# Output bias added by GpSimd, row maxima in two stages and new instruction orders in a gated attention and expert block

**Profiler page.** One profiled execution on the slowest core, in us unless ns is written; L12 is line 12 of the kernel. 1 busy time (PEld: TensorE's weight loads), 2 busy tenths in 40 slices (PEclk: granted clock), 3 DMA queues, 4 the chain that ended last, 5 costly groups with the idle time before them and its releaser, 6 DMA issues.

```text
span 120.7 us, 2176 instructions
## 1 busy us (share of the span) xinstructions
PE 110.9 (92%) x704; PEld 90.8 (75%) x704; DVE 101.0 (84%) x319; ACT 58.3 (48%) x128; POOL 12.9 (11%) x24
## 2 busy tenths in 40 slices
PE   4999998899979979797999989999999999999990
PEld 4999996488857858476999766676788788888870
DVE  5789969999579899888777869889799889799872
ACT  4957686988991137018452201202555534455421
POOL 6011000800035080800000000000000000000000
PEclk9999999999999999999999999999999999999999
DMA  3799500000000000000001399732819985640004
GB/s 94 209 245 426 214 5 0 0 3 0 0 0 5 0 0 0 0 8 0 0 0 27 125 280 303 227 111 97 249 24 278 304 253 176 203 148 31 0 30 144
DMA packets 6903, 12.74 MB, mean 106 GB/s; under 512 B 813, under 2 KB 2349, under 8 KB 6638
## 3 DMA queue, kind: packets, MB, share of 16 engines
q1 hardware_dynamic: 6894, 12.63, 32.7%
HBM read 11.97 MB, written 0.66 MB: 105 GB/s over the span
## 4 chain that ended last, share of the span: by engine, by line
PE 81%; DVE 7%; ACT 5%; issue 4%; POOL 0%; DVEq 0%; POOLq 0%
PE bank L705 11%; PE bank L707 11%; PE bank L706 11%; PE bank L854 10%; PE bank L714 7%; PE bank L908 6%; PE bank L781 3%; PE bank L808 3%; PE bank L767 3%; PE bank L835 2%; PE bank L735 2%; ACT prob L651 2%; PE bank L841 2%; PE bank L837 2%; PE bank L839 1%
## 5 line engine op out<-in xcount | busy, mean ns | idle before, releaser
L682 ACT ACTIVATE hid_hi<-keys 128x512 fp32r<-128x512 f32 x24 | 15.2, 633 | 18.3 <-PE bank L707 9.2
L528 DVE SCALAR_TENSOR_TENSOR keys<-bank,inT 128x512 f32<-128x512 f32 x32 | 21.2, 684 | 3.2 <-PE bank L707 1.2
L545 DVE TENSOR_TENSOR hid_lo<-keys,hid_hi 128x512 fp32r<-128x512 f32 x24 | 16.0, 685 | 1.1 <-ACT hid_hi L682 1.0
L854 PE MATMUL bank<-vw,prob 128*128 128x129 f32 x128 | 15.8, 278 | 0.2 <-ACT prob L651 0.2
L854 PEld LDWEIGHTS bank<-vw,prob 128*128 128x128 f32 x128 | 14.8, 191 | 0.9 <-issue 0.8
L705 PE MATMUL bank<-xm_hi,k_lo 128*128 128x512 f32 x32 | 14.8, 462 | 0.0
L651 ACT ACTIVATE prob<-bank 128x512 f32<-128x512 f32 x16 | 8.7, 601 | 11.1 <-PE bank L841 11.0
L707 PE MATMUL bank<-xm_hi,k_hi 128*128 128x512 f32 x32 | 12.6, 395 | 0.0
L706 PE MATMUL bank<-xm_lo,k_hi 128*128 128x512 f32 x32 | 12.6, 395 | 0.0
L441 DVE CUSTOM_DVE_ANT_0 junk<-bank,mask_b 128x512 bf16<-128x512 f32 x16 | 10.4, 689 | 1.5 <-PE bank L808 1.5
L714 PE MATMUL bank<-ident 128*128 128x128 f32 x48 | 9.5, 364 | 1.5 <-POOL ident L314 1.5
(11 more groups left out here) (136 smaller groups left out, 228.5 us busy)
## 6 DMA issues: line engine op xcount, KB each, us to landing
inT<-gate_rows SPq DMA_DIRECT2D x32, 256.0 KB, 3.6
keys<-keys_in SPq DMA_DIRECT2D x1, 1024.0 KB, 7.8
values<-values_in SPq DMA_DIRECT2D x1, 1024.0 KB, 9.9
out<-x_mid SPq DMA_DIRECT2D x4, 128.0 KB, 1.7
vecs_x<-x_in SPq DMA_DIRECT2D x1, 256.0 KB, 5.7
wb<-wb_in SPq DMA_DIRECT2D x1, 211.8 KB
wa<-wa_in SPq DMA_DIRECT2D x1, 208.0 KB, 3.1
cx<-ctx_in SPq DMA_DIRECT2D x2, 96.0 KB, 2.6
```

Of the source, the lines that this page charges most:

```text
L528: dve.scalar_tensor_tensor(hid[:, n % 3, :], bank[H_BANK[n % len(H_BANK)]][:, :], 0.0, gated[:, n % SLOTS, :], ALU.max, ALU.mult).then_inc ...
L545: dve.tensor_tensor(hid_lo[:, m % RING, :], hid[:, n % 3, :], hid_hi[:, m % RING, :].bitcast(F32), ALU.subtract).then_inc(hid_lo_ready, 1)
L682: act.activation(hid_hi[:, m % RING, :], hid[:, n % 3, :], ACT.Copy).then_inc(hid_hi_ready, 1)
L854: last = pe.matmul(bank_of(b, OUT + t)[:, WOA * a:WOA * a + WOA], prob[:, b % 2, a, j, P * t:P * t + P], vw[:, b, j, a, :], start=(j == 0) ...
```

**Starting point.**

- median of 3 executions: 123.44 us (122.72 to 123.64)
- profiled execution: 122.81 us, span 120.7 us
- TensorE matmul busy: 110.9 us, 92% of the span
- VectorE busy: 101.0 us, 84%
- ScalarE busy: 58.3 us, 48%
- GpSimd busy: 12.9 us, 11%
- chain that ended last: TensorE 81%, VectorE 7%, ScalarE 5%, issue 4%

**Computes.**

```python
# _L0_xattn_ref(x=ctx, latents=layernorm(x), mask, ...)
xn = layernorm(x, ln_x_g, ln_x_b)
ln = layernorm(latents, ln_l_g, ln_l_b)
q = ln @ Wq.T
kv = concat([xn @ Wkv.T, ln @ Wlkv.T], axis=1)
k, v = kv[..., :INNER], kv[..., INNER:]          # split into 2 heads of 64
qn = rmsnorm(q, qn_g) * SCALE
kn = rmsnorm(k, kn_g)
attn = softmax(where(full_mask, qn @ kn.T, -max))
out = (attn @ v) joined over heads
return out @ Wo.T + bo
# _L0_ffn_ref
gates = sigmoid(x @ expert_sel.T)                # top 4 of 32 kept, the others 0
scores = relu(einsum('nd,edf->nef', x, keys)) * gate_full[:, :, None]
return einsum('nef,efv->nv', scores, values)
# the block
x = x + tanh(g_xattn) * _L0_xattn_ref(ctx, _layernorm(x), ...)
x = x + tanh(g_ffn) * _L0_ffn_ref(_layernorm(x), ...)
```

**Modification.** The bias row is loaded by a DMA of its own onto all partitions (behind that of the mask) and scaled by the gate on ScalarE. GpSimd adds it to x, one half of the batches at a time, and `out_proj` starts from that sum. The row of ones, its column in the folded weights and the extra products of `vlat` are gone, and `vlat` becomes two products of 256 columns per batch. `row_max` is divided into two stages, so that other stages can stand between the two pairs of score tiles. All three lists are new; the diff shows their first parts on TensorE and ScalarE, up to the third batch's maxima. The number of `warm` stages stays 24.

```diff
 PE_ORDER = """
-    warm 0, warm 1, warm 2, warm 3, warm 4, warm 5, warm 6, warm 7, warm 8, warm 9, warm 10, warm 11, warm 12,
-    warm 13, warm 14, warm 15, turn_in 0, warm 16, fold 0, project 0, warm 17, warm 18, vctx 0, turn_in 1,
-    warm 19, vlat 0, project 1, warm 20, vlat 1, turn_in 2, warm 21, warm 22, turn_qk 0, vctx 1, warm 23,
-    row_max 0, vlat 2, vctx 2, turn_max 0, project 2, turn_in 3, weights 0.0, vlat 3, turn_qk 1, vctx 3,
-    project 3, turn_qk 2, weights 0.1, row_max 1, attend 0.0, turn_max 1, attend 0.1, weights 1.0, row_max 2,
+    warm 0, warm 1, warm 2, warm 3, warm 4, warm 5, turn_in 0, warm 6, warm 7, warm 8, project 0, warm 9,
+    warm 10, turn_in 1, warm 11, warm 12, fold 0, warm 13, warm 14, warm 15, project 1, vctx 0, warm 16, warm 17,
+    warm 18, vlat 0, turn_qk 0, warm 19, vctx 1, warm 20, turn_in 2, warm 21, warm 22, vlat 1, vctx 2, turn_in 3,
+    row_max 0.0, turn_qk 1, warm 23, vlat 2, row_max 0.1, vctx 3, project 2, turn_max 0, vlat 3, row_max 1.0,
+    weights 0.0, project 3, weights 0.1, row_max 1.1, turn_qk 2, attend 0.0, turn_max 1, attend 0.1, weights 1.0,
+    row_max 2.0, turn_qk 3, weights 1.1, row_max 2.1, attend 1.0, turn_max 2, row_max 3.0, weights 2.0,
...
 ACT_ORDER = """
-    stats_in 0, constants 0, stats_in 1, turn_in 0, fold 0, project 0, turn_in 1, stats_in 2, vlat 0,
-    split_keys 0, project 1, split_values 0, sum_qk 0, vctx 0, turn_qk 0, split_keys 1, vlat 1, split_values 1,
+    stats_in 0, constants 0, turn_in 0, stats_in 1, project 0, turn_in 1, split_keys 0, split_keys 1, fold 0,
+    sum_qk 0, project 1, split_values 0, stats_in 2, vctx 0, vlat 0, stats_in 3, turn_qk 0, turn_in 2, sum_qk 1,
...
+                    sp.dma_start(bo[:, :], wb_in[DH:DH + 1, B_WO:B_WO + D].to_broadcast([P, D])).then_inc(in_bo, 16)
...
+            def add_bias(h):
+
+                if h == 0:
+                    pool.wait_ge(bo_ready, 1)
+                    pool.wait_ge(in_x[1], 16)
+                else:
+                    pool.wait_ge(in_x[2], 16)
+                t = slice(HT * h, HT * h + HT)
+                pool.tensor_tensor(x_mid0[:, t, :], x[:, t, :], bo[:, :].unsqueeze(1).to_broadcast([P, HT, D]),
+                                   ALU.add).then_inc(bias_ready, 1)
+
             for b in range(HB):
                 low_parts(b, keys, k_hi, k_lo, keys_hi_ready, keys_lo_ready)
+                add_bias(b)
...
-            def row_max(b):
+            def row_max(b, t):
...
-                for i in range(BT * HEADS):
+                for i in range(HEADS * t, HEADS * t + HEADS):
...
+                if t < BT - 1:
+                    return
                 dve.wait_ge(max_taken, BT * HEADS * (b + 1))
...
+                dve.wait_ge(bias_ready, b // HB + 1)
                 for t in range(BT):
                     j = BT * b + t
                     last = dve.scalar_tensor_tensor(x_mid0[:, j, :], bank_of(b, OUT + t)[:, 0:D], rsum[:, j, 0:1],
-                                                    x[:, j, :], ALU.mult, ALU.add)
+                                                    x_mid0[:, j, :], ALU.mult, ALU.add)
...
-                act.activation(cnT[DC:DC + 1, :, :], ident[DC:DC + 1, 0:1].unsqueeze(2).to_broadcast([1, B, S]), ACT.Exp,
-                               scale=0.0).then_inc(row_ready, 1)
+                act.wait_ge(in_bo, 16)
+                act.activation(bo[:, :], bo[:, :], ACT.Copy, scale=tanh_g[:, 0:1]).then_inc(bo_ready, 1)
...
                 for t in range(BT):
-                    lat = xnT[:, b, P * t:P * t + P]
-                    for a in range(HEADS):
-                        o = bk[:, D * (HEADS * t + a):D * (HEADS * t + a) + D]
-                        last = pe.matmul(o, lat, folded[:, D * a:D * a + D], start=True, stop=(a > 0))
-                        if a == 0:
-                            pe.matmul(o, wb[:, B_ONE:B_ONE + P], wb[:, B_WO:B_WO + D], start=False, stop=True)
+                    last = pe.matmul(bk[:, HEADS * D * t:HEADS * D * (t + 1)], xnT[:, b, P * t:P * t + P],
+                                     folded[:, 0:HEADS * D], start=True, stop=True)
                 last.then_inc(vlat_done, 1)
```

More of the change, by code:

```diff
@@ new lines @@
+    turn_mid 0, attend 1.1, row_max 3.1, weights 2.1, select 0, attend 2.0, attend 2.1, turn_mid 1, turn_max 3,
+    turn_gates 0, select 1, weights 3.0, up 0.0, turn_gates 1, weights 3.1, up 0.1, up 0.2, attend 3.0,
+    turn_mid 2, attend 3.1, select 2, up 0.3, down 0.0, up 0.4, down 0.1, up 0.5, down 0.2, down 0.3, up 0.6,
+    turn_mid 3, down 0.4, up 0.7, up 0.8, down 0.5, turn_gates 2, select 3, up 0.9, up 0.10, down 0.6, up 0.11,
+    down 0.7, turn_res 0, up 0.12, down 0.8, turn_gates 3, up 0.13, down 0.9, turn_res 1, up 0.14, up 0.15,
@@ L72 @@
+    down 0.10, up 1.0, down 0.11, down 0.12, turn_res 2, up 1.1, down 0.13, up 1.2, up 1.3, up 1.4, down 0.14,
+    down 0.15, up 1.5, down 1.0, down 1.1, up 1.6, down 1.2, down 1.3, up 1.7, down 1.4, up 1.8, up 1.9, up 1.10,
+    up 1.11, down 1.5, down 1.6, up 1.12, down 1.7, down 1.8, up 1.13, up 1.14, up 1.15, down 1.9, down 1.10,
+    down 1.11, down 1.12, down 1.13, down 1.14, down 1.15, turn_res 3
 """
 DVE_ORDER = """
-    stats_in 0, norm_in 0, stats_in 1, scale_wo 0, norm_in 1, stats_in 2, sum_qk 0, stats_in 3, norm_in 2,
@@ L75 @@
[L75 to L84, removed]
+    stats_in 0, norm_in 0, stats_in 1, norm_in 1, scale_wo 0, stats_in 2, sum_qk 0, stats_in 3, norm_qk 0,
@@ new lines @@
+    sum_qk 1, norm_in 2, norm_in 3, turn_qk 0, norm_qk 1, row_max 0.0, turn_qk 1, row_max 0.1, shift_mask 0,
+    turn_max 0, sum_qk 2, row_max 1.0, norm_qk 2, sum_qk 3, row_max 1.1, norm_qk 3, turn_max 1, turn_qk 2,
+    out_proj 0, row_max 2.0, stats_mid 0, row_max 2.1, turn_qk 3, turn_max 2, norm_mid 0, row_max 3.0,
+    turn_mid 0, out_proj 1, stats_mid 1, select 0, norm_mid 1, row_max 3.1, turn_mid 1, turn_max 3, select 1,
+    out_proj 2, stats_mid 2, norm_mid 2, turn_mid 2, up 0.0, up 0.1, out_proj 3, up 0.2, stats_mid 3, up 0.3,
@@ new lines @@
+    up 0.4, norm_mid 3, up 0.5, select 2, turn_mid 3, up 0.6, up 0.7, up 0.8, select 3, up 0.9, split 0.8,
+    up 0.10, split 0.9, up 0.11, up 0.12, split 0.10, split 0.11, up 0.13, up 0.14, split 0.12, split 0.13,
+    up 0.15, split 0.14, up 1.0, up 1.1, split 0.15, split 1.0, split 1.1, up 1.2, up 1.3, up 1.4, split 1.2,
+    split 1.3, up 1.5, up 1.6, split 1.4, split 1.5, up 1.7, split 1.6, up 1.8, split 1.7, up 1.9, split 1.8,
+    up 1.10, up 1.11, split 1.9, split 1.10, up 1.12, split 1.11, up 1.13, split 1.12, up 1.14, up 1.15,
@@ L85 @@
+    split 1.13, split 1.14, split 1.15, finish 0, finish 1
 """
 ACT_ORDER = """
-    stats_in 0, constants 0, stats_in 1, turn_in 0, fold 0, project 0, turn_in 1, stats_in 2, vlat 0,
-    split_keys 0, project 1, split_values 0, sum_qk 0, vctx 0, turn_qk 0, split_keys 1, vlat 1, split_values 1,
-    turn_in 2, stats_in 3, vctx 1, split_keys 2, split_keys 3, vlat 2, sum_qk 1, vctx 2, project 2, turn_in 3,
-    weights 0.0, sum_qk 2, vlat 3, split_values 2, vctx 3, split_values 3, turn_qk 1, turn_qk 2, project 3,
@@ L91 @@
[L91 to L95, removed]
@@ L96 @@
-    split 1.7, split 1.8, split 1.9, split 1.10, split 1.11, split 1.12, turn_res 2, split 1.13, split 1.14,
-    split 1.15, turn_res 3
+    stats_in 0, constants 0, turn_in 0, stats_in 1, project 0, turn_in 1, split_keys 0, split_keys 1, fold 0,
+    sum_qk 0, project 1, split_values 0, stats_in 2, vctx 0, vlat 0, stats_in 3, turn_qk 0, turn_in 2, sum_qk 1,
+    vlat 1, turn_in 3, turn_qk 1, vctx 1, vlat 2, vctx 2, vctx 3, project 2, vlat 3, sum_qk 2, weights 0.0,
+    project 3, weights 0.1, sum_qk 3, split_values 1, turn_qk 2, split_keys 2, split_keys 3, weights 1.0,
@@ new lines @@
+    weights 1.1, stats_mid 0, turn_qk 3, weights 2.0, turn_mid 0, weights 2.1, select 0, stats_mid 1, turn_mid 1,
+    select 1, turn_gates 0, weights 3.0, turn_gates 1, split_values 2, split_values 3, weights 3.1, stats_mid 2,
+    turn_mid 2, stats_mid 3, turn_mid 3, select 2, select 3, split 0.8, split 0.9, turn_gates 2, split 0.10,
+    turn_gates 3, split 0.11, turn_res 0, split 0.12, split 0.13, split 0.14, split 0.15, split 1.0, split 1.1,
+    split 1.2, split 1.3, split 1.4, split 1.5, split 1.6, split 1.7, split 1.8, split 1.9, split 1.10,
@@ L98 @@
+    split 1.11, split 1.12, turn_res 1, split 1.13, split 1.14, turn_res 2, split 1.15, turn_res 3
 """
@@ L106 @@
 B_LV, B_CV = 0, HEADS * D
-B_WO = B_CV + HEADS * (DC + 1)
-B_ONE = B_WO + HEADS * D
-B_COLS = B_ONE + P
+B_WO = B_CV + HEADS * DC
+B_COLS = B_WO + HEADS * D
 def stages(order):
@@ L134, in gated_block @@
         folded = sb("folded", [P, 2 * HEADS * D])
+        bo = sb("bo", [P, D])
         mask_u8 = sb("mask_u8", [P, B, S], U8)
@@ L159, in gated_block @@
         inT = sb("inT", [P, SLOTS // 2, B, S])
-        xnT, cnT = inT[:, 0, :, :], inT[0:DC + 1, 1, :, :]
+        xnT, cnT = inT[:, 0, :, :], inT[0:DC, 1, :, :]
```

(45 more changed lines are left out.)

**Outcome.** Run time went down by 3.4%.

| | before | after |
|---|---|---|
| median | 123.44 us | 119.35 us (118.79 to 120.65, 4 runs) |
| ratio to before, 95% interval | | 0.9663 (0.9605 to 0.9722) |
| profiled execution, span | 122.81 us, 120.7 us | 118.79 us, 117.0 us |

What follows compares the result with a forecast made beforehand. TensorE was taken to bound the kernel, with VectorE and it holding each other up around the row maxima. 1.9 + 2.0 + 0.5 (earlier square sums and turning of batch 0) - 0.9 - 1.0 - 0.3 = 2.2 us less: 121.3 us, range 118.7 to 123.6.

Steps and rivals of the forecast that it cites:

- Divided row maxima: Around the row maxima, other products fill TensorE's wait for the first reduction, 2.5 us in all; counted as 2.0 us gained.
- The removed products: Latent values on TensorE: 0.87 us instead of 1.34 per batch, 1.9 us saved over four batches, all in a full queue.
- GpSimd's two additions are off the path: GpSimd's adding of the bias to x was claimed to cost nothing; no term in the sum.
- The wait for the bias: At the start, ScalarE's first copy of the transposes waits for the bias, landing at over 8.4 us: 0.3 us lost.
- the strongest way to a slower kernel: TensorE, stalled early, runs slow until 15 us and warm products cost in full: 5 us back against 4.4 gained, 124.1 us.
- Fewer warm products at the start: Fewer products keep TensorE busy before the first transposes, so the slow stretch at the start lasts longer: 1.0 us lost.
- more later: 15 warm products instead of 7 behind the first projection, 0.22 us each, 1.8 us, half in waits: 0.9 us lost.

**Why the prediction held, and which of its steps did not.**

The forecast was 121.3 us, 2.2 us faster (from 123.44 that is 121.2), with a range of 118.7 to 123.6. The direction was right and the time is inside the range, but the gain of 4.1 us is nearly twice the sum, and several terms were off by more than the total suggests: that the total came out inside the range is partly luck.

**The main cause of the gain** is that the new lists keep TensorE supplied through the attention, above all around the divided row maxima. With the new lists and the divided maxima, but the bias as before, the kernel was at 0.9728 of the time before (0.9649 to 0.9807), against 0.9663 for the whole change. The removed products of the bias add some 1.8 us to it on TensorE's timeline. The maxima hold TensorE for 3.1 us in place of 8.8. Neither half does it by itself. With the maxima divided in the old lists the kernel took 133.88 us (ratio 1.0769), because the stages put between the pairs were waiting for ScalarE; with all pairs joined in the new lists it took 131.79 us (1.0535). What is behind each of these two is a wait of TensorE and then a lower granted clock.

**Divided row maxima, forecast 2.0 us.** Mis-sized: I read the price from the 2.5 us of waiting in the table of waits, and took a VectorE over 90% busy as the limit. The stretch on the timeline is the measure, and it shrank by 5.7 us. Part of it was paid back by longer waits for the exponentials (1.8 us, 1.0 before) and by the warm products. VectorE was no limit: it is as busy as before between 35 and 55 us (18.3 us of 20 in both), but it had been idle just ahead of that. From 30 to 35 us it was busy for 3.04 of 5 us before and for 4.83 us after, and the reductions of the last three batches begin 1.7 to 4.7 us earlier. How much of the gain is the division and how much the rest of the new order isn't separated.

**The removed products, forecast 1.9 us, "certain".** The 0.47 us per batch are as forecast, and in the new lists they came off nearly in full: from the second batch's projection to the first weighted sum TensorE took 22.34 us with the new lists and the old bias, and 20.55 and 20.40 us in two traces of the kernel after. But that they count because they lie "in a full queue" failed in the old lists, from which it had been read. With only the bias brought in the new way and all lists as before, the time stayed (ratio 1.0011). With the bias left out altogether in the old lists it was 0.9867, and 0.6 us of the 1.9 arrived at the first `down` product: the products had filled waits. In whole times the share isn't settled, since the ratios of the kernel after (0.9663, and 0.9751 on another chip) and of the lists alone (0.9728) overlap.

**"GpSimd's two additions are off the path."** False in the old lists, with only the bias brought in the new way: an addition from 24.10 to 25.39 us held a VectorE instruction of 0.18 us for 1.05 us, and the second one held its like for 1.18 us. In the new lists the first addition ends just as that instruction comes up. GpSimd's timeline after, and VectorE's:

```profile
26.11 1.31 POOL L346 TENSOR_TENSOR x_mid<-vecs_x,bo 128x512 f32<-128x512 f32 x1
```

```profile
27.43 0.18 DVE L461 TENSOR_SCALAR shift_c<-mx 128x4 bf16<-128x4 f32 x1
```

The additions cost nothing visible there, by a margin of hundredths of a microsecond. By the Trainium skill, "SBUF — State Buffer", section "Who interferes with whom", VectorE instructions such as `tensor_scalar` can in a two-port mode claim the ports shared with GpSimd, and whichever of the two engines comes second is held until the first is done. By that rule the trace agrees: 1.05 us, ending with the addition.

**The wait for the bias, forecast 0.3 us of loss.** The loss is there, but it was reckoned from the wrong start. ScalarE's first copy of the transposes had started at 8.80 us, and I took the bias to push it later. It started at 8.11 us, since the new lists put it ahead of the second batch's statistics and put the transposes earlier on TensorE (6.39 us against 8.13). With the new lists and the old bias, whose row of ones ScalarE still made, it started at 7.60 us. So the wait of 1.63 us for the bias held the copy up by 0.5 us and the first projection started 0.16 us later (8.80 against 8.64). When the kernel after was run again, the copy started at 8.43 us and TensorE waited 0.94 us for it; products ran at about half rate until 14.8 us, and the second batch's projection started 2.1 us later. This is the path that I had named as the strongest way to a slower kernel, TensorE stalled and then slow until 15 us. It does occur in the kernel after, at 2.1 us in place of the 5 us that I gave it.

**Fewer warm products at the start, forecast 1.0 us of loss, and more later, 0.9 us.** The first was right in size where it stands: the first projection took 1.84 us to its successor, 0.86 before. Together they were oversized at the end. With ten of the late ones moved ahead of the first transposes the projection ran at full speed and the queue was 2.2 us shorter, yet the span fell by 0.4 us only, since VectorE and ScalarE weren't ready.

**What isn't explained.** From the first projection to the first `down` TensorE lost 5.7 us of maxima and 1.9 us of products, and gained 1.8 us of warm products, 0.9 us of folding that stood ahead of it before, 1.0 us of slow projection and 0.2 us of other waits: 3.7 us less. The start is 0.9 us earlier. That gives 4.6 us against 3.76 measured; the other 0.8 us are in small gaps that I couldn't assign.

**What to carry to other kernels.**

Price a stall by the whole stretch that a stage holds its engine on the timeline, not by the table of waits, and then ask what is ready to stand in it: an old stall may be covering the latency of another engine, and a stage that is not ready only moves it. Work taken from a full queue counts only if the engine that comes next in the chain is ready sooner, so try it in the order in which it will run. An addition on GpSimd is not free for VectorE merely because its result is needed late; look at which small VectorE instructions fall under it.

**What the runs showed of the hardware.**

- Idle time of TensorE in the middle of the kernel can cost more than itself. With the last batch's maxima joined in the new lists, after a wait of 2.00 us at 46 us, the granted clock was 0.54 from 50 to 55 us, so mostly the lower of its levels, 1.2 GHz, and the stretch from the first weighted sum to the first `down` product took 5.4 us more. With the first batch's maxima joined one wait of 0.94 us was followed by a granted clock of 0.66 from 25 to 30 us in the profiled execution, while two other executions had a mean clock of 1.0 and lost nothing. In the kernel after, a wait of 1.03 us at 42 us left the clock at 1.00. The Trainium skill, "TensorE: Matmul & The Clock Gate", section "HAM oscillation — how this bites in real kernels", tells of a kernel whose TensorE waits some 3 to 5 us for transfers, with the lower clock for the products behind each wait. The traces agree in kind, but here shorter waits were enough: 16 products took 3.42 us behind the wait of 2.00 us, and 2.02 us elsewhere.
- At the start products ran at half their later rate although the granted clock was reported as 1.00: in the kernel before until about 7.5 us, in the kernel after until about 10.6 us. When that kernel was run again they did so until 14.8 us, and there the clock read 0.81 from 5 to 10 us and 0.50 from 10 to 15 us.
- A VectorE instruction of 4 elements per partition lasted 1.05 us in place of 0.18 beside a GpSimd addition of 128 x 512 elements, and one of 2 elements 0.81 us in place of 0.17 beside GpSimd's conversion of the mask, while larger instructions beside GpSimd's work kept their time: the reductions of 128 x 512 that read the score banks took 0.69 us beside it as elsewhere.
